# Six of nine experts of a token pair run inside the next pair, two channel pairs convolved on TensorE, and two unit-diagonal copies moved one turn on

### What is the reference?

```python
# layer 0, sequence mixing
mixed = h @ W_qkv.T                      # 2048 channels
mixed = silu(causal_depthwise_conv(mixed, conv_w))   # 4 taps
q, k, v = split(mixed); beta = sigmoid(h @ W_b.T)
g = -exp(A_log) * softplus(h @ W_a.T + dt_bias)
for t:  S = S * exp(g_t); S += k_t (beta_t * (v_t - S k_t)); o_t = S q_t
x = x + rmsnorm(o * silu(h @ W_z.T)) @ W_out.T
# layer 0, experts: sum_e rw_e * (silu((x w1_e + b1) * (x w3_e + b3)) w2_e + b2) + shared
# layer 1
x = x + softmax(causal(rotate(q) rotate(k).T / sqrt(8))) v @ Wo
x = x + gelu(ln(x) W1 + b1) W2 + b2
h = norm(x)
x = x + gelu(h shared_up) shared_down + sum_e rw_e * gelu(h up_e) down_e
```

### Which lines change?

Three things are changed. (1) Of the nine experts of a pair six, not three, run inside the next pair: the three more (4, 5, 6) between the score products and the row maxima of the attention, which then use one set of four PSUM banks in place of two in turn. The norm of the next pair moves ahead, and the loads of the attention weights move behind the last delta turn. (2) For channel pairs 0 and 1 the four taps are folded into four projection matrices, made once at the start; TensorE then makes the convolution by four accumulating matmuls with shifted outputs, and one SiLU reads PSUM. (3) The copies `unit_blocks` 0 and 1 are made in the next turn. Two tiles share memory with others to make room for the folded matrices.

```diff
+FOLDED = 2
+NC = NP - FOLDED
...
-LATE_BANKS = ((0, 1, 0, 1), (1, 2, 3, 5))
-LATE_DOWN = (6, 6, 5)
-LATE = (EXPERTS - 3, EXPERTS - 2, EXPERTS - 1)
+FIRST_LATE, SCORE_LATE, PROJ_LATE, MLP_LATE = 3, (4, 5, 6), 7, 8
+FIRST_UP, FIRST_DOWN = (0, 1, 0, 1), 6
+SCORE_UP, SCORE_DOWN = (4, 5, 4, 5), (6, 7, 3)
+PROJ_UP, PROJ_DOWN = (1, 2, 3, 5), 6
+MLP_DOWN = 5
...
-AHEAD = 4
+AHEAD = 1
...
-        eps = carve(1, [VH, DH])
+        eps = xs64[:, 0:VH, :]
...
-        qstate = carve(1, [VH, DH])
+        w_tap = carve(1, [2 * FOLDED, TAPS, P])
...
-                    sp.dma_start(a_wqkv, t["a_wqkv"]).then_inc(s["w_c_in"], 16)
-                    sp.dma_start(a_wo, t["a_wo"]).then_inc(s["w_c_in"], 16)
-                    sp.dma_start(a_w1, t["a_w1"]).then_inc(s["w_c_in"], 16)
-                    sp.dma_start(a_w2, t["a_w2"]).then_inc(s["w_c_in"], 16)
...
+            sp.dma_start(a_wqkv, t["a_wqkv"]).then_inc(s["w_c_in"], 16)
+            sp.dma_start(a_wo, t["a_wo"]).then_inc(s["w_c_in"], 16)
+            sp.dma_start(a_w1, t["a_w1"]).then_inc(s["w_c_in"], 16)
+            sp.dma_start(a_w2, t["a_w2"]).then_inc(s["w_c_in"], 16)
...
+            def silu_folded(f, p):
+                act.wait_ge(s["folded_psum"], FOLDED * f + p + 1)
+                if p == 0:
+                    after(act, "qs_psum", 2 * (f - 1))
+                act.activation(mix_qk[f % 2][:, 2 * p:2 * p + 2, :], ps[:, PAIR_BANK[p], :].rearrange("p (m t) -> p m t", m=2),
+                               ACT.Silu).then_inc(s["qk_silu"], 1)
 
...
+                if has_i:
+                    unit_blocks(i, 0)
+                    unit_blocks(i, 1)
...
-                    seed(f, 0)
-                    seed(f, 1)
+                    silu_folded(f, 0)
...
+                    silu_folded(f, 1)
...
-                    unit_blocks(n, 0)
-                    unit_blocks(n, 1)
...
-                    silu(f, 0)
...
-                    silu(f, 1)
...
                     load_table(ACT.Gelu)
-                    hidden(it - 1, LATE[0], LATE_BANKS[0], 0)
-                load_table(ACT.Exp)
+                    hidden(it - 1, FIRST_LATE, FIRST_UP, 0)
+                act.wait_ge(s["w_c_in"], 16 * 9)
...
+                if it > 0:
+                    for k, e in enumerate(SCORE_LATE):
+                        hidden(it - 1, e, SCORE_UP, (k + 1) % 2)
                 for c in range(G):
                     turned_q(c)
+                load_table(ACT.Exp)
...
+            pe.wait_ge(s["tap_ones"], 1)
+            for m in range(2 * FOLDED):
+                pe.wait_ge(s["tap_diag"], TAPS * (m + 1))
+                pe.matmul(ps[:, m, :], v_tok[:, 0, 0:2, :].rearrange("p a b -> p (a b)"), w_tap[:, m, :, :].rearrange("p a b -> p (a b)"),
+                          start=True, stop=True).then_inc(s["tap_psum"], 1)
...
+            def convolve_folded(f, m, n, has_n):
+
+                p, j = m // 2, m % 2
+                if j == 0:
+                    pe.wait_ge(s["d_hT_ready"], f + 1)
+                    pe.wait_ge(s["taps_ready"], 2 * FOLDED)
+                    if has_n:
+                        pe.wait_ge(s["dm_ready"], CH * NB * n + p + 7)
+                for sh in range(TAPS):
+                    mm = pe.matmul(ps[:, PAIR_BANK[p], j * SEQ + sh:(j + 1) * SEQ], w_tap[:, m, TAPS - 1 - sh, :],
+                                   hT3[:, f % 3, 0:SEQ - sh], start=(sh == 0), stop=(sh == TAPS - 1), skip_group_check=True)
+                if j == 1:
+                    mm.then_inc(s["folded_psum"], 1)
...
-                    project(f, 0, n, has_n)
+                    project(f, 2, n, has_n)
...
-                    project(f, 1, n, has_n)
+                    convolve_folded(f, 0, n, has_n)
...
-                    project(f, 2, n, has_n)
+                    convolve_folded(f, 1, n, has_n)
...
+                if has_f:
+                    convolve_folded(f, 2, n, has_n)
+                    convolve_folded(f, 3, n, has_n)
...
-                    base = 4 * (u % 2)
-                    if u >= 2:
+                    base = 4 * (u % 2) if it == 0 else 0
+                    if it == 0 and u >= 2:
                         pe.wait_ge(s["max_ready"], it * UNITS + u - 1)
+                    elif it > 0 and u >= 1:
+                        pe.wait_ge(s["max_ready"], it * UNITS + u)
                     else:
 
                         pe.wait_ge(s["qT_ready"], it * G * 2 + 4 * (u + 1))
+                    if it > 0 and u == 1:
+                        pe.wait_ge(s["qT_ready"], it * G * 2 + 4)
                     if u == 3:
...
+                    if it > 0 and u == 0:
+
+                        pe.wait_ge(s["qT_ready"], (it + 1) * G * 2)
+                    if it > 0 and u % 2 == 0:
+                        up(it - 1, SCORE_LATE[u // 2], SCORE_UP)
+                    elif it > 0 and u < UNITS - 1:
+                        down(it - 1, SCORE_LATE[u // 2], SCORE_DOWN[u // 2], (u // 2 + 1) % 2)
...
+                    if u == 0 and it > 0:
+
+                        pe.wait_ge(s["q2_ready"], (it + 1) * G)
+                        down(it - 1, SCORE_LATE[2], SCORE_DOWN[2], 1, range(0, 2))
                     if u >= 1:
                         values(u - 1)
+                    if u == 1 and it > 0:
+                        down(it - 1, SCORE_LATE[2], SCORE_DOWN[2], 1, range(2, G))
...
-                    up(it - 1, LATE[2], UP_BANKS)
-                    down(it - 1, LATE[2], LATE_DOWN[2], 1)
+                    up(it - 1, MLP_LATE, UP_BANKS)
+                    down(it - 1, MLP_LATE, MLP_DOWN, 1)
...
-                here = LATE[0] if more else EXPERTS
+                here = FIRST_LATE if more else EXPERTS
...
+            dve.wait_ge(s["w_a_in"], 64)
+            dve.memset(v_tok[:, 0, 0:2, :], 1.0).then_inc(s["tap_ones"], 1)
+            for m in range(2 * FOLDED):
+                for tap in range(TAPS):
+                    dve.tensor_scalar(w_tap[:, m, tap, :], ident, conv_w[:, m, tap:tap + 1], None, ALU.mult)\
+                        .then_inc(s["tap_diag"], 1)
+            for m in range(2 * FOLDED):
+                dve.wait_ge(s["tap_psum"], m + 1)
+                dve.tensor_tensor(w_tap[:, m, :, :], ps[:, m, :].rearrange("p (a b) -> p a b", a=TAPS),
+                                  over_heads(w_mix[:, m * P:(m + 1) * P], TAPS), ALU.mult).then_inc(s["taps_ready"], 1)
...
-                    convolve(me, f, 0)
-                    convolve(me, f, 1)
+                    convolve(me, f, 2)
...
-                    for p in range(2, NP):
+                    for p in range(FOLDED + 1, NP):
...
+                if it > 0:
+                    for k, e in enumerate(SCORE_LATE):
+                        accumulate(it - 1, e, SCORE_DOWN[k])
...
-                for e in range(LATE[0] if more else EXPERTS):
+                for e in range(FIRST_LATE if more else EXPERTS):
-                    if more and e == AHEAD - 2:
+                    if more and e == AHEAD - 1:
                         first_norm(me, it + 1, 0)
-                    if more and e == AHEAD - 1:
                         first_norm(me, it + 1, 1)
```

More of the change, by code:

```diff
@@ L339, in squared, with from_query @@
             return dm[i % 2][:, 0:VH // 2, :].rearrange("p h (a d) -> p (h a) d", d=DH)
+        def from_query(i):
+            return dm[i % 2][:, VH // 2:VH, :].rearrange("p h (a d) -> p (h a) d", d=DH)
         def hz_slot(i, c):
@@ L394, in _ @@
                 if it + 2 == SEQS - 1:
-                    sp.wait_ge(s["mix_psum"], NP * SEQS)
+                    sp.wait_ge(s["mix_psum"], NC * SEQS)
                     sp.dma_start(w1, t["w1"]).then_inc(s["w1_in"], 16)
@@ L598, in seed @@
             def seed(f, p):
-                act.wait_ge(s["mix_psum"], NP * f + p + 1)
-                if p == 0:
-                    after(act, "qs_psum", 2 * (f - 1))
+                act.wait_ge(s["mix_psum"], NC * f + p - FOLDED + 1)
+                if p == FOLDED:
+                    after(act, "ks_psum", 2 * (f - 1))
                 if p == QK_TILES:
@@ L610, in silu @@
             def silu(f, p):
-                act.wait_ge(s["conv_done"], NP * f + p + 1)
+                act.wait_ge(s["conv_done"], NC * f + p - FOLDED + 1)
                 if p < QK_TILES:
@@ L677, in solved64 @@
                 after(act, "b64_psum", 4 * n)
+                after(act, "o_psum", 4 * n)
                 act.activation(xs64[64:128, hs, :], ps[64:128, LEVEL64[2 * c + g], :].rearrange("p (h d) -> p h d", d=DH), ACT.Copy)\
@@ L691, in solutions @@
                     after(act, "o_psum", 4 * i)
+                    act.wait_ge(s["b64_psum"], 4 * (i + 1))
                 else:
@@ L859, in pair_layers @@
                 act.wait_ge(s["w_b_in"], 16 * 10)
-                act.wait_ge(s["w_c_in"], 16 * 9)
                 for k, i in enumerate(UP_ORDER):
@@ L910, in pair_layers @@
                 if it > 0:
-                    hidden(it - 1, LATE[1], LATE_BANKS[1], 1)
```

(51 more changed lines are left out.)

18 lines of the change are left out of this document (9 added, 9 removed).

### What did one profiled run look like?

How to read it: one execution, slowest core, us unless ns; L and a number is a source line. 1 busy time by engine, 2 the same in 40 slices (tenths; PEclk the granted TensorE clock), 3 DMA queues, 4 the chain that set the end, 5 groups by cost and what they waited for, 6 DMA issues and landing times.

```text
span 1601.1 us, 26853 instructions
## 1 busy us (share of the span) xinstructions
PE 1360.9 (85%) x11048; PEld 979.9 (61%) x11048; DVE 911.8 (57%) x2365; ACT 727.3 (45%) x1353; POOL 194.6 (12%) x186
## 2 busy tenths in 40 slices
PE   2768898898979879788867878999899889998899
PEld 2445767576666757567845536675566656765466
DVE  4696879879696988966235422453324723355221
ACT  1647375655647465664223233532345234442442
POOL 5011121202111121211110000000100001000000
PEclk9768779797887979896659679995999979997999
DMA  3000000000000000000300000000000000000000
GB/s 118 4 1 5 1 2 11 2 11 2 11 1 1 11 2 8 2 30 2 145 10 7 1 1 1 0 8 1 1 7 1 7 1 8 0 1 1 2 7 7
DMA packets 15067, 17.69 MB, mean 11 GB/s; under 512 B 2568, under 2 KB 13217, under 8 KB 14561
## 3 DMA queue, kind: packets, MB, share of 16 engines
q1 hardware_dynamic: 12768, 14.09, 2.7%
q0 software_dynamic: 576, 1.76, 0.3%
q10 hardware_dynamic: 1600, 0.12, 0.1%
HBM read 13.87 MB, written 2.10 MB: 10 GB/s over the span
## 4 chain that ended last, share of the span: by engine, by line
PE 61%; DVE 24%; ACT 9%; issue 3%; POOL 1%; DMA 1%; SPq 0%; DVEq 0%; ACTq 0%
PE ps L1399 7%; PE ps L1390 7%; PE ps L1349 6%; PE ps L1031 5%; DVE arena L1715 4%; PE ps L1013 4%; DVE arena L1718 4%; PE ps L1482 2%; DVE arena L1959 2%; PE ps L1450 2%; ACT arena L899 2%; PE ps L1157 2%; PE ps L1089 2%; PE ps L1502 1%; PE ps L998 1%
## 5 line engine op out<-in xcount | busy, mean ns | idle before, releaser
L1633 DVE SCALAR_TENSOR_TENSOR arena<-ps,conv_w,arena 128x255 f32<-128x255 f32 (+2 forms) x384 | 163.8, 475 | 19.5 <-ACT arena L607 14.9
L851 ACT ACTIVATE arena<-ps 128x512 f32<-128x512 f32 x144 | 85.3, 597 | 162.1 <-PE ps L1390 162.0
L1399 PEld LDWEIGHTS ps<-arena 128*128 128x128 f32 x1152 | 133.2, 192 | 25.5 <-issue 11.0
L1399 PE MATMUL ps<-arena 128*128 128x128 f32 x1152 | 135.2, 276 | 7.1 <-ACT arena L851 4.1
L1390 PE MATMUL ps<-arena 128*128 128x512 f32 x288 | 131.0, 600 | 0.0
L1880 DVE SCALAR_TENSOR_TENSOR arena<-ps,gates,arena 128x128 f32<-128x128 f32 x128 | 36.0, 344 | 131.4 <-PE ps L1399 131.4
L514 POOL TENSOR_TENSOR rstd<-var_eps,half_power 128x2 f32<-128x2 f32 (+1 forms) x28 | 23.3, 832 | 678.1 <-DVE var_eps L1604 678.1
L1031 PE MATMUL ps<-arena 64*128 64x256 f32 x256 | 83.4, 465 | 16.1 <-ACT arena L616 16.1
L1701 DVE TENSOR_TENSOR arena<-ps,arena 128x512 f32<-128x512 f32 x64 | 44.1, 689 | 85.8 <-PE ps L1031 75.4
L1031 PEld LDWEIGHTS ps<-arena 64*128 64x128 f32 x256 | 52.6, 222 | 62.0 <-DVE arena L1703 25.0
L474 POOL TENSOR_TENSOR arena<-con,log_decay 128x512 f32<-128x512 f32 x64 | 67.6, 1068 | 180.6 <-PE ps L1013 78.7
(11 more groups left out here) (246 smaller groups left out, 2974.9 us busy)
## 6 DMA issues: line engine op xcount, KB each, us to landing
arena<-in_routed_up SPq DMA_DIRECT2D x1, 2048.0 KB, 9.8
arena<-in_routed_down SPq DMA_DIRECT2D x1, 2048.0 KB, 15.6
x_ln<-in_x SPq DMA_DIRECT2D x8, 128.0 KB, 2.3
arena<-in_w_mix SPq DMA_DIRECT2D x1, 1024.0 KB, 9.8
x_in<-in_x SPq DMA_DIRECT2D x8, 128.0 KB, 2.3
out_x<-x_res SPq DMA_DIRECT2D x8, 128.0 KB, 1.9
arena<-out_x SPq DMA_DIRECT2D x4, 256.0 KB, 2.8
out_x<-arena SPq DMA_DIRECT2D x4, 256.0 KB, 2.2
```

What stands on the lines that cost most here:

```text
L851: act.activation(hid1[half][:, i, :], ps[:, banks[i], :], ACT.Gelu).then_inc(s["mgelu"], 1)
L1399: mm = pe.matmul(ps[:, bank, c * P:(c + 1) * P], hid1[half][:, i, c * P:(c + 1) * P], m_down[:, e, i, :], start=(i == 0), stop=(i == HT1 - 1))
L1633: ins = dve.scalar_tensor_tensor(conv_tile(f, m)[:, sh:SEQ], ps[:, PAIR_BANK[p], j * SEQ:(j + 1) * SEQ - sh], conv_w[:, m, TAPS - 1 - sh:T ...
```

### How fast was the old version?

| | |
|---|---|
| time before, median of 3 | 1593.55 us (1593.5 to 1601.99) |
| profiled execution, its own time | 1602.93 us |
| its span | 1601.1 us |
| mean granted clock of TensorE | 0.852 of full |
| busy: TensorE / its weight loads | 1360.9 us (85%) / 979.9 us (61%) |
| busy: VectorE / ScalarE / GpSimd | 911.8 us (57%) / 727.3 us (45%) / 194.6 us (12%) |
| chain that ended last, by engine | TensorE 61%, VectorE 24%, ScalarE 9%, issue 3% |
| DMA | 17.69 MB, mean 11 GB/s |

### What did the forecast say?

Delta turns were bound by VectorE in the inverse stretch, then by three nearly busy engines; pair layers were priced by TensorE work and clock. 1593.5 - 20 + 4 - 24 = 1553.5, shaded to 1556 us, range 1525 to 1590.

### What happened to the run time?

The edit saved 1.1% of the run time.

The changed kernel took 1580.65 us (median of 4 runs, 1575.02 to 1581.68), the kernel before, in 4 runs beside it, 1597.77 us (1593.5 to 1606.65). The ratio is 0.9885, with a 95% interval of 0.984 to 0.9929: 17 us less, between 11 and 26 us by the interval. The profiled execution of after took 1575.02 us, its span is 1573.2 us; it is the fastest of the four, the other three took 1580.61 to 1581.68 us.

A forecast was written before the change was run, and what follows sets the result against it.

The forecast's parts named there:

- 20 us from the delta turns: Delta turns: the fold and the moved copies take off 2.5 us a turn over 8 turns, -20 us.
- 4 us of cost at the start: Start: preparing the taps costs VectorE about 6 us before the first norm, partly regained, +4 us.
- 24 us from the pair layers: Pair layers: three experts leave each packed block, -21 us, attention adds 13: -8 a pair, three pairs, -24 us.
- 2.5 us taken back for new waits: Attention scores: the sum of 1553.5 us is shaded to 1556 for new waits of the single score buffer.
- 13 us more: Attention with three experts: 18 us added at unchanged clock, 9 if dense matmuls hold 2.4 GHz; 13 taken between them.
- 2.5 us a turn from the fold and the copies: Delta turn: VectorE and ScalarE are relieved, the fold's matmuls land mostly in 7.4 idle us of the inverse stretch; -2.5 us.
- 2.6 at the most: The 17 us behind the inverse: TensorE's 14.4 us stay, so at most 2.6 us come off there.
- a little: Delta turn: a little of the gain returns where the unit-diagonal copies now stand; no separate size given.
- The fold's 5.2 us of TensorE work a turn: Delta turn: the fold gives TensorE 16 matmuls for 4, 12 x 0.43 = 5.2 us a turn.
- The other side: Clock falls to 1.2 GHz among score products, experts at half speed; folded matmuls delay solves: about 1603 us; slower 0.08.

### Why was the prediction wrong about the delta turns and right about the experts?

The forecast was 1556 us, 37.5 us less; measured were 17 us less. It had three terms: 20 us from the delta turns, 4 us of cost at the start, 24 us from the pair layers, and 2.5 us taken back for new waits.

**The main cause of the gain: the clock in the attention.** With the six late experts alone, and neither the fold nor the moved copies, the kernel took 1579.71 us (ratio 0.9869), the full change 1580.65 us (0.9885). The experts carry all of it. In the pair layers the same 4640 matmuls took 700.1 us of TensorE before and 669.2 us after, while TensorE's idle time grew from 76.9 to 80.8 us. Run back to back ahead of the score products instead of between them, the same experts left the kernel at 1613.6 us, slower than before, with TensorE 24.4 us longer busy than in the interleaved form: the score products fell back to 1.2 GHz. The forecast had the mechanism and size about right here: 24 us were forecast for this part, and the traces of before and after differ by 27.5 us in it, the medians with the experts alone by 21 us. An attention stage with three experts in it was assumed to cost 13 us more. Cut at the first row maxima of each pair and at the end, the four spans changed by -22, -12, -8 and +15 us, where moving 21 us of expert work at no other effect would give -21, 0, 0 and +21: the three stages cost about 9, 13 and 15 us.

**The step that failed: 2.5 us a turn from the fold and the copies.** It was taken from busy times in the 17 us behind the inverse: VectorE, ScalarE and TensorE were each over 14 us busy, and it was concluded that freeing VectorE and ScalarE shortens the stretch until TensorE's 14.4 us bind, while the fold's matmuls fit into TensorE's idle time in the stretch of the inverse. With both parts in, nothing came off the total against the experts alone (1580.65 and 1579.71 us). Busy sums do not say which engine a stretch waits for. It is held by an order: the projection of channel pair 5 of 8 stands behind TensorE's solves and decay sums, and also needs a bank that VectorE's convolutions free, and both are ready at about the same time, 17.8 us behind the inverse. When two of three further taps were left out on VectorE, 53 us over four turns, those turns took 366.8 instead of 365.6 us. When half of the 64-row solves and merges was left out on TensorE, 8.7 us over the four turns, they took 366.2 us. The fold takes 20 us from VectorE in four turns and gives TensorE 16 us, and they took 364.3 us with the full change, 368.5 us in the trace before: little more apart than two traces of the same delta arithmetic, 365.6 and 368.5 us. Both leave-outs kept what follows on the chain of waits, 10.0 us of copies and SiLUs on ScalarE.

**What came off and what came back.** Behind the inverse, the key products start 26.0 us after its end where it had been 27.6 us (means of five turns): 1.6 us came off where the forecast had 2.6 at the most. Most of these 1.6 us is ScalarE's: from its first seed of pair 5, the scaled copy that starts the convolution, to the key products it took 10.0 us before and 8.5 to 9.1 us after, with two copies and two SiLUs gone. The stretch of the inverse itself, forecast to take the extra matmuls into its idle time, grew from 36.1 to 37.4 us and took most of it back, which the forecast had as "a little"; with the fold and without moved copies it was 36.8 us, with neither 36.0 us. The copies are on the chain of waits of after, at the head of the next turn (L674):

```profile
599.68 0.88 ACT arena L594 x3
600.56 0.91 ACT arena L674
601.50 1.06 ACT arena L674
602.80 0.63 ACT arena L653
```

Putting them back, with the fold kept, gave 1581.32 us, so with the fold their place does not matter to the total. Without the fold it did a little: 1576.33 us with the copies moved, 1579.71 us with them in their own turn.

**The prices, one of them right by luck.** The fold's 5.2 us of TensorE work a turn was 12 x 0.43 us, but the trace has two records for each of these matmuls (256 for 128 in eight turns), so one cost 76.6 / 128 = 0.60 us. The folded ones are cheaper, 60.4 / 128 = 0.47 us, and the two differences cancel: measured were 5.0 us. On VectorE 0.475 us is the mean length of an operation; the busy time per operation is 163.8 / 384 = 0.43 us, and 5.1 us a turn left instead of 5.7.

**The start.** The forecast of +4 us was near: preparing the taps delays the second sequence's norm from 51.7 to 57.4 us. Without the fold, with the other parts kept, the kernel took 1576.33 us, 4.3 us less than with it; the intervals of their ratios overlap.

**The other side.** That the clock would fall among the interleaved experts, for 1603 us, did not happen: the granted clock was 1.00 through them. What the clock is worth is seen in the other order, the same work as a block, which cost 34 us, over two thirds of it busy time of TensorE.

The Trainium skill, page "TensorE: Matmul & The Clock Gate", section "HAM oscillation — how this bites in real kernels", explains falls of the clock by waits for data in which TensorE stands idle. These traces do not fit that. In the 16 us of the scores before, TensorE was 14.69 us busy and its largest gap was 0.80 us, and still the granted clock averaged 0.72. With the experts as a block it fell once after 7 us in which TensorE was busy for 6.84 us, while a stretch busy for 3.85 of 6.8 us kept 1.00. The measurement decides: the thin, 8-row products went with the fall, and with 128-row matmuls between them it did not come. In that form the waits for row maxima among the scores are gone as well (28.00 of 28.00 us busy), and no run takes away the one without the other.

What stays open: the kernel with the experts alone gained 21 us at the median, the one with the moved copies besides 24 us, the full change 17 us. The intervals overlap, so there may be no difference; with the fold's cost at the start there may be one.

### What carries over to other kernels?

When three engines are all nearly busy in a stretch, ask at which instruction their paths meet, and what each would wait for if it came earlier; if two paths of the same length meet, relieving one is worth nothing. Leaving the work out for one run shows the most that it can be worth, before a fold or a move is built. If dense work can stand between thin matmuls, try it there: here the same three experts a pair cost 34 us more as a block ahead of them than in between.

### What was not expected of the hardware?

- The granted clock fell to 1.2 GHz in the 16 us of score products that read 8 rows, with TensorE 14.69 us busy, and stayed at 0.50 from 1277 to 1286 us while TensorE was busy without a gap (9.00 of 9.00 us). After a dense block of some 24 us it fell again within 4 to 7 us of such products (1.17 us for a group at 1282 us, 2.09 us at 1290 us). With 3.8 us of 128-row matmuls after every 1.6 us of scores it stayed at 2.4 GHz.
- Two profiled executions with the same code in the delta part (the experts alone, and the experts as a block) differed by 2.2 us there (the pairs' first norm at 824.0 and 826.2 us), the four executions of the changed kernel by 6.7 us, and the kernel before ranged from 1593.5 to 1608 us over all runs. Effects of under about 5 us can't be read from one trace of each.
